# A decoder layer on one core: additions to acc moved in VectorE's order, and cross attention's weights loaded without a ring

## The edit

Two things are changed. In self attention, VectorE's order within a slot: in an odd slot the addition of the even slot's second output comes ahead of the masks, instead of behind the copy of V; in an even slot the addition of its first output comes ahead of the inversions, instead of behind them.

In the passage to cross attention the ring is gone: all 16 raw pieces have a place of their own (the memory of `w_lo`, which then is written in place), and are loaded by four transfers of four pieces, with no wait between them. The low parts of V's four pieces go from GpSimd to VectorE, at the head of its cross attention. Batch 0 is normalized earlier in each engine's order (GpSimd takes the root before the pieces of Q, ScalarE normalizes before it rounds them), and is turned into two banks of the scores between K's last two projections and the second of V. Batch 1 is turned one step sooner within slot 0.

```diff
@@ self attention, VectorE @@
                 if opening:
                     rope(t, k, 0, ...)
+                if odd and live(t, 5):
+                    add_output(t - 1, (k - 1) % 8, 1)
                 if live(t, 1):
                     mask_and_max(t - 1, 0)
                     mask_and_max(t - 1, 1)
...
                     v_out(t - 1, ...)
-                if odd and live(t, 5):
-                    add_output(t - 1, (k - 1) % 8, 1)
...
                     rope(t, k, 1, ...)
+                if not odd and o_live(t, k):
+                    add_output(t, k, 0)
                 if live(t, 1):
                     invert(t - 1, 0)
                     invert(t - 1, 1)
                 if odd and o_live(t, k):
                     add_output(t, k, 1)
-                if not odd and o_live(t, k):
-                    add_output(t, k, 0)
@@ cross attention, loads @@
-            def load(n):
-                sp.dma_start(stage[:, n % STG, :], T["w_cross"][n]).then_inc(stage_in[n % STG], 16)
+            def load(first):
+                sp.dma_start(w_raw[:, first:first + 4, :],
+                             T["w_cross"][first:first + 4].rearrange("n p k -> p n k")).then_inc(raw_in[first], 16)
             sp.dma_start(c_raw[:], T["ctxT"][0]).then_inc(c_in, 16)
-            for n in range(STG):
-                load(n)
+            load(K_)
+            load(V_)
...
-            for n in range(STG, PIECES):
-                sp.wait_ge(w_ready, n - STG + 1)
-                load(n)
+            load(Q_)
+            load(O_)
@@ TensorE @@
-                     (lambda b: (project_k(b, 2), project_k(b, 3), project_v(b, 1))),
+                     (lambda b: (project_k(b, 2), project_k(b, 3), turn_first(b), project_v(b, 1))),
...
+                    if isinstance(b, int) and b == 0 and i == 2:
+                        turn_x(1, 0)
+                        turn_x(1, 1)
                     if live(pb):
                         mix(pb, par if i else 1 - par, pc)
-                    if i == 2 and live(b + 1):
+                    if i == 2 and live(b + 1) and not (isinstance(b, int) and b < 1):
                         turn_x(b + 1, 0)
@@ VectorE @@
+            for n in range(V_, V_ + 4):
+                split_low(n)
             dve.wait_ge(o_added, ATTEND_DONE)
...
+                    if isinstance(b, int) and (b, i) in ((-1, 1), (0, 2)):
+                        take_x(b + 1, 0)
+                        take_x(b + 1, 1)
...
+                        if isinstance(b, int) and b == -1:
+                            x1_statistics(0)
+                            take_v(0, 1 - par, 0)
@@ ScalarE @@
-                            if i == 1:
+                            if i == (0 if b == -1 else 1):
                                 x1_norm(nb)
+                            if b == -1 and i == 1:
+                                round_x(nb, 0)
+                                round_x(nb, 1)
@@ GpSimd @@
-            for n in range(K_, Q_):
+            for n in range(K_, K_ + 4):
                 split_low(n)
             pool.wait_ge(o_added, ATTEND_DONE)
             pool.wait_ge(small_in, SMALL)
             add_bias(0)
+            root(0, 0, (x1_ready, 0))
             for n in range(Q_, Q_ + 4):
                 split_low(n)
```

More of the change, by code:

```diff
@@ L834, in cross_attention @@
     K_, V_, Q_, O_ = 0, 4, 8, 12
-    PIECES, STG = 16, 4
+    PIECES = 16
     HEADS_IN = 4
@@ L852, in cross_attention @@
         w_hi = sb("xw_hi", [P, PIECES, 512], F32R)
+        with nc.sbuf_tensor("xw_raw", [P, PIECES, 512], F32) as w_raw:
+            pass
         w_lo = sb("xw_lo", [P, PIECES, 512], F32R)
-        stage = sb("xstage", [P, STG, 512])
+        x_ahead = sb("x_ahead", [P, 4, 512])
         c_raw = sb("c_raw", [P, CH, S])
@@ L897, in cross_attention @@
         wo_ready = sem("wo_ready")
-        stage_in = [sem(f"xstage_in{i}") for i in range(STG)]
+        raw_in = {first: sem(f"xraw_in{first}") for first in (K_, V_, Q_, O_)}
         w_rounded = sem("xw_rounded")
@@ L1020, in project_v @@
                 if isinstance(b, int) and b == 0:
-                    pe.wait_ge(w_ready, V_ + 4)
+                    pe.wait_ge(wo_ready, 4)
                 pe.wait_ge(kq_out, b * 8 + (1, 3)[j])
@@ L1028, in turn_x @@
                 pe.wait_ge(x1_ready, b * 2 + j + 1)
-                if j == 0:
+                if isinstance(b, int) and b == 0:
+                    pe.wait_ge(o_added, ATTEND_DONE)
+                elif j == 0:
                     pe.wait_ge(kq_out, b * 8 + 4)
@@ L1033, in turn_x @@
                 for c in range(CH):
-                    last = pe.transpose(psP[j][:, c * P:(c + 1) * P],
+                    last = pe.transpose(turned_x(b, j)[:, c * P:(c + 1) * P],
                                         x1[:, j, c * P:(c + 1) * P], ident[:])
@@ L1039, in project_q @@
                 if isinstance(b, int) and b == 0:
-                    pe.wait_ge(w_ready, Q_ + o + 1)
+                    pe.wait_ge(w_ready, 4 + o + 1)
+                    if o == 0:
+                        pe.wait_ge(kq_out, 4)
+                    if o == 1:
+                        pe.wait_ge(v_out, 2)
                 if o == 0:
@@ L1045, in project_q, with turn_first @@
                 feature_chunk(psP[o % 2], Q_, o, x_hi, x_lo).then_inc(kq_mm, 1)
+            def turn_first(b):
+                if isinstance(b, int) and b == 0:
+                    turn_x(0, 0)
+                    turn_x(0, 1)
             PARTS = ((lambda b: (project_k(b, 0), project_k(b, 1), project_v(b, 0))),
-                     (lambda b: (project_k(b, 2), project_k(b, 3), project_v(b, 1))),
+                     (lambda b: (project_k(b, 2), project_k(b, 3), turn_first(b), project_v(b, 1))),
                      (lambda b: project_q(b, 0)),
@@ L1086, in output @@
                 if isinstance(b, int) and b == 0:
-                    pe.wait_ge(wo_ready, CH)
+                    pe.wait_ge(wo_ready, 2 * CH)
                 if j == 0:
@@ L1123, in tile_at, with turned_x, split_low @@
             return b * 2 + j
+        def turned_x(b, j):
+            return psS[j] if isinstance(b, int) and b == 0 else psP[j]
         def vector(dve):
+            def split_low(n):
+                dve.wait_ge(w_rounded, n + 1)
+                nc.vector.tensor_tensor(w_lo[:, n, :], w_raw[:, n, :], w_hi[:, n, :].bitcast(F32),
+                                        ALU.subtract).then_inc(wo_ready, 1)
+            for n in range(V_, V_ + 4):
+                split_low(n)
             dve.wait_ge(o_added, ATTEND_DONE)
@@ L1167, in take_x @@
                 tok = slice(j * P, (j + 1) * P)
-                nc.vector.tensor_tensor(x_lo[:, :, tok], psP[j][:, :].rearrange("p (c t) -> p c t", c=CH),
+                nc.vector.tensor_tensor(x_lo[:, :, tok], turned_x(b, j)[:, :].rearrange("p (c t) -> p c t", c=CH),
                                         x_hi[:, :, tok].bitcast(F32), ALU.subtract).then_inc(t_out, 1)
@@ L1248, in emit @@
                         for n in range(O_, PIECES):
-                            dve.wait_ge(w_rounded, n + 1)
-                            nc.vector.tensor_tensor(w_lo[:, n, :], stage[:, n % STG, :],
-                                                    w_hi[:, n, :].bitcast(F32), ALU.subtract).then_inc(wo_ready, 1)
+                            split_low(n)
                     pb, pc = before(b, i)
+                    if isinstance(b, int) and (b, i) in ((-1, 1), (0, 2)):
+                        take_x(b + 1, 0)
+                        take_x(b + 1, 1)
                     if live(pb):
                         norm(pb, pc)
-                    if i == 2 and live(b + 1):
+                    if i == 2 and live(b + 1) and not (isinstance(b, int) and b < 1):
                         take_x(b + 1, 0)
@@ L1258, in emit @@
                     if i == 0:
-                        if live(b + 1):
+                        if isinstance(b, int) and b == -1:
+                            x1_statistics(0)
+                            take_v(0, 1 - par, 0)
+                        elif live(b + 1):
                             take_v(b + 1, 1 - par, 0)
@@ L1291, in round_piece @@
             def round_piece(n):
-                act.wait_ge(stage_in[n % STG], (n // STG + 1) * 16)
-                nc.scalar.copy(w_hi[:, n, :], stage[:, n % STG, :]).then_inc(w_rounded, 1)
+                act.wait_ge(raw_in[n // 4 * 4], 16)
+                nc.scalar.copy(w_hi[:, n, :], w_raw[:, n, :]).then_inc(w_rounded, 1)
             def round_c(b):
@@ L1320, in round_x @@
                 tok = slice(j * P, (j + 1) * P)
-                nc.scalar.copy(x_hi[:, :, tok], psP[j][:, :].rearrange("p (c t) -> p c t", c=CH)
+                nc.scalar.copy(x_hi[:, :, tok], turned_x(b, j)[:, :].rearrange("p (c t) -> p c t", c=CH)
                                ).then_inc(t_rounded, 1)
@@ L1387, in emit @@
                         ahead["take_recips"](act, 1)
```

(15 more changed lines are left out.)

## The program it belongs to

```python
x = layernorm(x + attn(x))         # 16 heads of 128, rotary, causal; scores outside the mask are 0, not -inf
x = layernorm(x + xattn(x, ctx))   # 16 heads of 32, key mask, own layernorm, scaled by res_scale
x = layernorm(x + ffn(x))          # weights as signs, activations rounded to 8 bits, gelu, layernorm
# attn: s = where(causal, q @ k.T / sqrt(128), 0);  m = max|s|;  w = sign(s) * exp(|s| - m)
#       out = (w / (sum|w| + 1e-6)) @ v @ W_O + b_O
# x, ctx: (8, 256, 512); W_Q, W_K, W_V, W_O: 16 x 512 x 128; cross weights: four of 512 x 512
```

## Baseline

| what | value |
|---|---|
| time, median of 3 | 1482.44 us (1480.84 to 1486.72) |
| profiled execution | 1481.49 us, its span 1479.4 us |
| TensorE matmul busy | 1397.4 us, 94% |
| VectorE busy | 1210.3 us, 82% |
| ScalarE, GpSimd busy | 808.1 us, 668.1 us |
| granted TensorE clock, mean | 0.981 of full speed |
| chain that ended last | TensorE 54%, VectorE 30%, issue 10% |

### Its profile

How to read it: one execution, slowest core, us unless ns; L and a number is a source line. 1 busy time by engine, 2 the same in 40 slices (tenths; PEclk the granted TensorE clock), 3 DMA queues, 4 the chain that set the end, 5 groups by cost and what they waited for, 6 DMA issues and landing times.

```text
span 1479.4 us, 25466 instructions
## 1 busy us (share of the span) xinstructions
PE 1397.4 (94%) x8610; PEld 1097.0 (74%) x8610; DVE 1210.3 (82%) x1982; ACT 808.1 (55%) x1813; POOL 668.1 (45%) x760
## 2 busy tenths in 40 slices
PE   8999999999999999999999999978999999887895
PEld 6888888888888888888888888767777777432232
DVE  6888887888888888887888888744778889889996
ACT  6344544445444544454455555544555555686884
POOL 6534334335334343433432524261244443577774
PEclk9999999999999999999999999999999999998898
DMA  7301101011010110021112111140000003223443
GB/s 270 115 16 42 59 1 43 30 42 43 29 43 15 42 57 15 15 72 44 29 64 74 50 43 44 59 133 15 16 16 16 14 14 115 75 39 75 100 86 89
DMA packets 73477, 79.95 MB, mean 54 GB/s; under 512 B 46102, under 2 KB 46614, under 8 KB 72988
## 3 DMA queue, kind: packets, MB, share of 16 engines
q1 hardware_dynamic: 73372, 78.73, 17.4%
HBM read 59.83 MB, written 8.40 MB: 46 GB/s over the span
## 4 chain that ended last, share of the span: by engine, by line
PE 54%; DVE 30%; issue 10%; ACT 2%; POOL 2%; DMA 1%; DVEq 1%; POOLq 0%; SPq 0%; ACTq 0%
PE psum L344 10%; PE psum L346 9%; PE psum L345 9%; DVE rope_b L543 6%; PE psum L993 4%; PE psum L995 4%; PE psum L994 4%; DVE total_e L556 3%; DVE p L552 3%; PE psum L388 3%; DVE acc L586 3%; DVE s L524 2%; PE psum L1061 2%; PE psum L409 2%; DVE hn L1750 2%
## 5 line engine op out<-in xcount | busy, mean ns | idle before, releaser
L776 POOL TENSOR_TENSOR qk<-rope_a,rope_b 128x512 f32<-128x512 f32 x128 | 176.8, 1381 | 552.0 <-DVE rope_b L543 552.0
L344 PE MATMUL psum<-x_hi,w_hi 128*128 128x512 f32 x512 | 210.8, 412 | 0.8 <-DVE x_lo L484 0.8
L346 PE MATMUL psum<-x_hi,w_lo 128*128 128x512 f32 x512 | 202.1, 395 | 0.0
L345 PE MATMUL psum<-x_lo,w_hi 128*128 128x512 f32 x512 | 201.2, 393 | 0.0
L543 DVE SCALAR_TENSOR_TENSOR rope_b<-psum,qk_bias,sin 64x512 f32<-64x512 f32 x256 | 192.0, 750 | 3.7
L642 ACT ACTIVATE e<-s 128x384 f32<-128x384 f32 x128 | 66.3, 518 | 230.0 <-DVE s L524 230.0
L524 DVE SCALAR_TENSOR_TENSOR s<-psum,tri 128x384 f32<-128x384 f32 x128 | 70.7, 553 | 120.4 <-PE psum L388 120.4
L344 PE MATMUL psum<-w_hi,x_hi 128*128 128x256 f32 x512 | 147.5, 288 | 1.2 <-DVE v L566 1.2
L345 PE MATMUL psum<-w_lo,x_hi 128*128 128x256 f32 x512 | 144.7, 283 | 0.0
L346 PE MATMUL psum<-w_hi,x_lo 128*128 128x256 f32 x512 | 144.6, 282 | 0.0
L656 ACT ACTIVATE e<-p 128x128 f32<-128x128 f32 x128 | 39.3, 307 | 187.5 <-DVE p L552 187.5
(11 more groups left out here) (190 smaller groups left out, 3794.9 us busy)
## 6 DMA issues: line engine op xcount, KB each, us to landing
stage<-w_self_dram SPq DMA_DIRECT2D x64, 256.0 KB, 2.9
w_raw<-w_ffn_dram SPq DMA_DIRECT2D x32, 512.0 KB, 3.6
acc<-x_dram SPq DMA_DIRECT2D x4, 1024.0 KB, 6.3
w_signs<-w_sign SPq DMA_DIRECT2D x16, 256.0 KB, 2.1
c_raw<-ctxT_dram SPq DMA_DIRECT2D x8, 512.0 KB, 3.5
xstage<-w_cross_dram SPq DMA_DIRECT2D x16, 256.0 KB, 3.0
w<-w_signs SPq DMA_DIRECT2D x2, 2048.0 KB, 11.6
out_dram<-yb SPq DMA_DIRECT2D x16, 256.0 KB, 2.1
```

The lines of the kernel that those rows point to most:

```text
L344: pe.matmul(ps, ah, bh, start=n == 0, stop=False)
L345: pe.matmul(ps, ah, bl, start=False, stop=False)
L346: last = pe.matmul(ps, al, bh, start=False, stop=n == len(pairs) - 1)
L776: nc.gpsimd.tensor_tensor(qk[:, k % 2, which, :], rope_a[:, which, :], rope_b[:, which, :], ALU.add).then_inc(qk_ready, 1)
```

## Forecast, written ahead of the run

It took TensorE to bound self attention, stopping only where an output projection waits for VectorE to empty the one output bank. 1482.4 - 17 (self attention) - 5 (passage) gave about 1460 us, range 1448 to 1473 us.

## Timing with the edit

Change in run time: -2.7%.

The changed kernel takes 1442.26 us (1440.79 to 1442.96), the kernel before in the same comparison 1481.91 us: a ratio of 0.973, 95% interval 0.9718 to 0.9743, 39.7 us less. The prediction was 1460 us, range 1448 to 1473 us; the direction was right, the size about half of what came.

What follows compares the result with a forecast made beforehand.

Steps and rivals of the forecast that it cites:

- both waits of a pair of slots: Self attention: output projections wait for VectorE's additions in even and odd slots; both waits should vanish, 11.5 us in 42 waits.
- the price of a wait: Self attention: about 16 us of TensorE waiting over some 950 us, with a little ramp 17 us together.
- the ramp at the restart: Self attention: about 0.27 us at each TensorE restart, up to 17 us more over 64 restarts; only a little counted.
- nearly full of matmuls: Self attention: windows and slots have little room left, so only a little ramp counts; 17 us together.
- The feared side effects: Self attention: inversions come 0.7 us later, mostly hidden by GpSimd's sum of the keys; masks and normalization might be delayed.
- strongest way to end slower: Self attention: delayed masks and normalization cost 0.5 us per pair, 16 us over 32 pairs: 1495 us; slower by over 0.5%: 0.06.
- the prediction counted 5 us: Passage to cross attention: up to 8 us stand open, a new wait for the first turn takes some back; 5 us counted.
- One of its reasons: Passage: splitting V's pieces on VectorE shortens the 4.8 us that V's projection waits for GpSimd's low parts.
- The other reason: Passage: normalizing before O's pieces shortens the first Q's wait of up to 3.0 us for x_lo.
- the granted clock of 0.80: Passage: TensorE was busy for 16.75 of 25 us at this clock, so up to 8 us stand open.

## Review

### Why the prediction was right in direction and half the size

The prediction said that TensorE bounds self attention, that it stops where an output projection waits for VectorE to empty the one output bank into `acc`, and that moving the additions forward removes both waits of a pair of slots. That was right, and it is the main cause of the outcome: with the two additions moved alone the kernel took 1451.96 us against 1480.7 us, 28.7 us of the 39.7 us. The weight loads that waited for an addition fell from 30.0 us in 60 waits to 0.5 us in 2.

The step that failed is the price of a wait. The prediction took the matmuls' idle time, 16 us over the stage (the trace has 16.4 us in 58 waits), and of the ramp at the restart, up to 17 us more, it counted "only a little", because the stage looked nearly full of matmuls: 17 us together. But 28.4 us came in self attention, so 12 us of the ramp were real. At one restart compared row by row, the starts of three successive matmuls came 0.50 us later in sum than in the kernel after, where the matmul's row showed 0.24 us of idle time. The weight-load rows were near the right number from the start: 30.0 us of waiting in 60 waits, of which 0.5 us were left and 1.6 us, in one place, came back as another wait. Moving the even slots' addition alone took 14.8 us off (30 waits, 16.3 us of weight loads), the odd slots' alone 13.3 us (30 waits, 13.6 us); so each wait pays by itself, and the one of the even slots hardly more than the other. Taking 0.04 us off each wait, the gap between two weight loads within an output (0.23 us from start to start, 0.19 us of load), gives 27.6 us, closer still to the 28.4 us, but that subtraction is not shown: at that restart the loads ahead came 0.12 us apart, with no gap between them, and more was lost (0.50 us) than the load's idle time (0.45 us).

Being nearly full of matmuls was the wrong reason. The stretch from 400 to 697 us, before and after (us, then busy time of matmuls, weight loads, VectorE, ScalarE, GpSimd with instructions, clock, DMA):

```profile
400.00:697.00 297.00, 292.45 (x1634) 251.94 (x1633) 248.42 (x442) 143.05 (x415) 113.66 (x138) 1.00 0.11 37
```

```profile
400.00:697.00 297.00, 297.00 (x1701) 260.21 (x1700) 253.16 (x460) 150.07 (x429) 124.93 (x149) 1.00 0.13 41
```

Matmul busy time rose from 98.5% to 100%, by 1.6%; weight-load busy time rose by 3.3% (260.21 / 251.94), and that is about what the stage gained: from the first addition to the last 905.7 us before and 879.0 us after, a ratio of 1.030. The Trainium skill (Perfetto Trace Analysis, section Identifying the Most-Contended Engine) says that matmul busy share is no good measure of TensorE's headroom, since matmuls are pipelined, and that the weight loads' busy share is better; this trace agrees, by the two percentages just given.

The feared side effects stayed small. The prediction's strongest way to end slower was that the later inversions and VectorE's standing at the head of the odd slot would delay masks and normalization, by 0.5 us for each of 32 pairs of slots (its 1495 us is not the sum of its own terms, which is 1482.4 + 16 - 5 = 1493.4 us). In the 400 to 697 us of the kernel after no wait of TensorE's turns appears. VectorE standing at the head of the odd slot for the output (49.5 us in 34 waits) cost nothing in that stretch either, since the scores that it needs next come behind that output in TensorE's order. From 60 us to the end of self attention TensorE's waits ahead of its turns grew from 1.8 us in 2 times to 4.1 us in 4. One of the two new ones, 1.7 us at 770.5 us, replaces a wait of 1.6 us for the addition in the same slot before (at 796.5 us); ahead of it VectorE had stood for 4.95 us, for nothing that the profile shows. The other is 0.7 us near the end.

In the passage the prediction counted 5 us, and 9.9 us came (the passage alone took the kernel from 1480.7 to 1470.78 us). One of its reasons was wrong: it said that splitting V's pieces on VectorE would shorten the wait of V's projection. From the last addition to V's projection it took 7.7 us before and 7.8 us after, and with V's low parts back on GpSimd the kernel took 1442.57 us, the same as with them on VectorE. The wait changed its owner, from GpSimd's low parts (4.8 us) to ScalarE's copy of the keys, which stood behind VectorE's subtractions and small constants (4.9 us). The other reason held: from the last addition to the first projection of Q took 22.9 us before and 18.9 us after, and to the first score 30.4 and 25.1 us. These 5.3 us are the earlier turn of batch 0 with what goes with it; the loads without a ring are part of that and were not tried apart, so their own share stays open.

The prediction left two things out of the passage. The first is batch 1's turn: the 5.9 us that TensorE waited for the low part of x were two waits, 3.0 us ahead of batch 0's first projection of Q and 2.9 us ahead of batch 1's, and it counted only the first. With batch 1 turned one step earlier, the step from the third to the fourth score of slot 0 fell from 9.8 to 6.4 us, and with that turn put back the kernel took 1446.24 us, 4.0 us more. The second is the clock behind these waits; it named the granted clock of 0.80 in that stretch, but gave it no term of its own. TensorE stood for 3 us, and the next 3 us ran at a granted clock of 0.52 and 0.50; in the kernel after it does not stand so long there and the clock stays at 1.00. With some 12 matmuls each time 0.21 instead of 0.12 us apart, this is an estimated 2 us, contained in the steps just named. 5.3 and 3.4 us make 8.7 of the 9.9 us; 0.2 us more lie in the fourth score, and 1.0 us behind the last score of cross attention (220.1 us to the end before, 219.1 us after), which was not traced to a cause.

### What to carry to other kernels

Where TensorE streams matmuls with a weight load each, price a wait by the idle time before the weight load that waits, and not by the idle time of the matmul behind it: here 30.0 us against 16.4 us, and 28.4 us came. Count the waits by their times as well as their sum (5.9 us in 2 times were two places to mend), and look at the granted clock behind each. An engine with time to spare should empty a bank that the bounding engine needs before it does work that nobody waits for yet, even if it then has to stand and wait itself. When a share of work is moved to another engine to end a wait, look at what stands behind it in that engine's order: V's low parts left GpSimd's queue and held up constants that the same projection needed.

### What the runs showed of the hardware that was not expected

VectorE's subtraction of a 128x512 piece took 0.68 us before, where GpSimd was idle. In the changed kernel's passage four such subtractions took up to 1.83 us: three of them, beside GpSimd, 1.75 to 1.83 us, and the fourth, which began at 954.7 us, behind GpSimd's last instruction (it ended at 954.27 us), 0.68 us again. Before, then after (ns, shortest, median and longest):

```profile
L1250 DVE TENSOR_TENSOR xw_lo<-xstage,xw_hi x4: 681/684/685, 996.4 to 998.2; 128x512 fp32r<-128x512 f32 x4
```

```profile
L1146 DVE TENSOR_TENSOR xw_lo<-xw_raw,xw_hi x4: 676/1751/1830, 949.6 to 954.7; 128x512 fp32r<-128x512 f32 x4
```

Two additions of GpSimd in the same stretch took 3.41 us, and 2.52 us in the kernel before:

```profile
950.86 3.41 POOL L1479 TENSOR_TENSOR acc<-acc,b_o 128x512 f32<-128x512 f32 x2
```

The Trainium skill (SBUF — State Buffer, section SBUF: two separate sides) says that VectorE and GpSimd share a pair of ports to SBUF that one instruction holds to its end while the other engine stands; for a VectorE instruction with two inputs from SBUF, as here, it names this against GpSimd instructions that read SBUF. The traces agree in kind: an instruction of VectorE that reads two SBUF tiles grew by 1.1 us beside GpSimd's, which took 1.3 to 1.7 us each. In the run with V's low parts on GpSimd even an addition on 128x1 (`rs`) took VectorE 1.29 us beside GpSimd, against 0.15 us in the changed kernel. Whether the ports are the cause was not tried by a run of its own.
